# First attention on VectorE: where the NF4 levels stand among the steps of the softmax

## The diff under test

Two levels that VectorE did after the low part of each head's result (`attn_low`) are taken out there. Two come between maximum and division for head 1 and for head 2, and one after the maximum of head 3. The number of levels in a group stays 60: the count left over at the group's end takes up the difference. ScalarE's order is unchanged.

```diff
                 for h in (1, 2, 3):
                     if h > 1:
                         bias_and_max(h - 1)
+                        nf4_levels(2)
                         normalize(h - 1)
                     nf4_levels(6 if h == 2 else 5)
                     attn_low(h - 1)
-                    nf4_levels(2)
                 bias_and_max(3)
+                nf4_levels(1)
                 if is_last(g):
                     for n in range(4):
                         add_last(dve, n)
```

## What the kernel has to compute

```python
score = jnp.einsum('bqhd,bkhd->bhqk', h_q, h_k) + position_bias[None]
score = jnp.where(m, score, -jnp.inf)
score = jnp.where(m, jax.nn.softmax(score, axis=-1), 0.0)
attn = jnp.einsum('bhqk,bkhd->bqhd', score, h_v)
```

```python
normalized = flat / jnp.where(absmax == 0, 1.0, absmax)   # blocks of 64
idx = jnp.searchsorted((NF4_CODE[:-1] + NF4_CODE[1:]) * 0.5, normalized)
return (NF4_CODE[idx] * absmax).reshape(shape)
```

## The kernel as it stood

| what | value |
|---|---|
| median of 3 runs | 1556.19 us |
| profiled execution: its time / its span | 1559.65 us / 1557.7 us |
| TensorE matmul, busy | 1454.6 us (93%) |
| VectorE, busy | 1135.4 us (73%) |
| ScalarE, busy | 858.2 us (55%) |
| GpSimd, busy | 429.2 us (28%) |
| mean granted clock of TensorE | 0.977 |

### Its profile

The page is one execution under the profiler, slowest core; times in us unless marked ns, Lnnn a source line. Parts: engine busy times, 40 slices in busy tenths (PEclk is TensorE's granted clock), DMA queues, the critical chain, the costliest instruction groups (busy, mean ns, idle before and its releaser), DMA issues. The chain is left out here.

```text
span 1557.7 us, 24646 instructions
## 1 busy us (share of the span) xinstructions
PE 1454.6 (93%) x7373; PEld 1212.8 (78%) x7374; DVE 1135.4 (73%) x1835; ACT 858.2 (55%) x2000; POOL 429.2 (28%) x408
## 2 busy tenths in 40 slices
PE   4779999999999999999999998999978999789998
PEld 3657887887888888888878887888766788578877
DVE  7587898889788887888987146685554888777733
ACT  5277477476676666674764342564324888233221
POOL 4323332333343143143333110000005555043300
PEclk8999999999999999999999999999999999989999
DMA  5411210310302212112112003110004442054201
GB/s 172 162 52 48 89 50 31 103 45 20 114 34 66 68 54 69 52 47 88 44 37 74 1 28 127 55 41 1 1 1 108 100 104 76 1 166 124 65 14 41
DMA packets 66138, 100.17 MB, mean 64 GB/s; under 512 B 8679, under 2 KB 33928, under 8 KB 65928
## 3 DMA queue, kind: packets, MB, share of 16 engines
q1 hardware_dynamic: 58300, 84.26, 17.3%
q0 software_dynamic: 2240, 7.34, 1.8%
q10 hardware_dynamic: 5548, 7.94, 1.4%
HBM read 84.62 MB, written 12.80 MB: 63 GB/s over the span
## 5 line engine op out<-in xcount | busy, mean ns | idle before, releaser
L199 DVE SCALAR_TENSOR_TENSOR ncode<-nsign,ncode 128x512 f32<-128x512 bf16 (+1 forms) x462 | 366.1, 793 | 61.2 <-ACT nsign L736 28.2
L736 ACT ACTIVATE nsign<-nnorm 128x512 bf16<-128x512 f32 x420 | 247.5, 626 | 51.6 <-DVE ncode L199 46.5
L668 POOL CAST qk_hi<-raw_qk 128x512 fp32r<-128x512 f32 x62 | 44.9, 724 | 369.3 <-PE pj L941 355.5
L744 ACT ACTIVATE prob<-prob,nmax 128x128 f32<-128x128 f32 x256 | 99.2, 389 | 50.2 <-DVE nmax L856 50.2
L939 PE MATMUL pj<-v_hi,cT_hi 128*128 128x512 f32 x264 | 104.3, 395 | 7.0 <-ACT V L701 7.0
L939 PE MATMUL pj<-cT_hi,qk_hi 128*128 128x512 f32 x256 | 105.9, 414 | 0.3 <-ACT V L701 0.2
L940 PE MATMUL pj<-v_lo,cT_hi 128*128 128x512 f32 x264 | 103.4, 392 | 0.0
L939 PE MATMUL pj<-xT_hi,qk_hi 128*128 128x512 f32 x256 | 101.3, 396 | 0.5 <-ACT V L701 0.5
L941 PE MATMUL pj<-cT_hi,qk_lo 128*128 128x512 f32 x256 | 101.8, 398 | 0.0
L940 PE MATMUL pj<-cT_lo,qk_hi 128*128 128x512 f32 x256 | 101.8, 397 | 0.0
L941 PE MATMUL pj<-v_hi,cT_lo 128*128 128x512 f32 x256 | 100.1, 391 | 0.0
(11 more groups left out here) (250 smaller groups left out, 3778.9 us busy)
## 6 DMA issues: line engine op xcount, KB each, us to landing
raw_qk<-in_wqk SPq DMA_DIRECT2D x31, 512.0 KB, 4.4
raw_o<-in_wo SPq DMA_DIRECT2D x32, 256.0 KB, 2.7
nraw<-in_nf_src POOLq DMA_DIRECT2D x28, 256.0 KB, 4.1
raw_v<-in_wv SPq DMA_DIRECT2D x28, 256.0 KB, 4.5
nf_dq<-nraw ACTq DMA_DIRECT2D x28, 256.0 KB, 2.8
raw<-nf_dq SPq DMA_DIRECT2D x22, 256.0 KB, 2.9
raw_first<-in_gq SPq DMA_DIRECT2D x18, 256.0 KB, 2.8
k1d_hi<-k_dram SPq DMA_DIRECT2D x32, 128.0 KB, 2.6
```

Source lines behind the costliest of these rows:

```text
L199: return dve.scalar_tensor_tensor(code, sign, float(NF4_CODE[k + 1]), code, op0=ALU.min, op1=ALU.max)
L668: pool.tensor_copy(dst, src).then_inc(s_whi, 1)
L736: act.activation(nsign[:, k % 4, :], nnorm[:, c % 2, :], ACT.Sign, bias=-nf4_threshold(lev)).then_inc(s_nsign, 1)
L744: e = act.activation(prob[:, h % 2, tile(b)], prob[:, h % 2, tile(b)], ACT.Exp, bias=nmax[:, h % 2, b:b + 1], accum_out=rsum[:, h % 2, b:b ...
```

## Timing with the edit

Slower: a run takes 0.99% more time than it did.

The changed kernel takes 1573.75 us (median of 5, 1569.35 to 1574.91); the kernel before, measured beside it, 1556.57 us. The ratio is 1.0099, 95% interval 1.0077 to 1.0122: slower by about 1%. The profiled execution took 1573.75 us with a span of 1571.7 us, and the mean granted clock fell from 0.977 to 0.970.

What follows compares the result with a forecast made beforehand. TensorE was taken to bound the stage, stopping only at head 1's and 2's transposes. Three groups at +0.8 us and four between -0.2 and +0.8 us gave +1.6 to +5.6, near +3: 1559.2 us, range 1553.5 to 1564.5.

Steps and rivals of the forecast that it cites:

- The direction: Whole kernel: slower 0.45, within 0.2% 0.42, faster by over 0.2% 0.13; most likely near +3 us.
- the first mechanism: Head 1, ScalarE: sign 32 ahead of the exponentials needs level 28, now behind both maxima; exponentials start 1.2 us later.
- the sum: Seven groups: three at +0.8 us, four between -0.2 and +0.8 us; +1.6 to +5.6 us in all.
- head 2's gain: Transposes of head 2: exponentials start earlier, so TensorE's wait of 0.4 us for VectorE's division goes away.
- a held sign: ScalarE at head 1: sign 32 waits for level 28, done at 347.0 us, and takes 0.63 us before the exponentials.
- Head 1's delay: Transposes of head 1: exponentials 1.2 us later, TensorE waits that much more unless the division gains it back.
- four groups get off cheaply: Head 1's division in about four of seven groups: starting later may escape GpSimd's slowing and spare up to 1 us.
- The way to a faster time: Division escapes the slow half everywhere, head 2 keeps its gain: some 4 us less, 1552 us; faster by over 0.2%: 0.13.

## Review

### Why the prediction was wrong

The prediction was 1559.2 us with a range of 1553.5 to 1564.5; measured were 1573.75 us. The direction and the first mechanism were right. What failed is the sum: it priced the change by a wait of TensorE that grows by at most 0.8 us a group after head 2's gain, and it had no term for the group's end or for the clock.

- **The main cause** is a held sign. ScalarE writes sign 32 ahead of head 1's exponentials, and that sign waits for level 28, which the change put behind both maxima. The prediction said so. Writing that one sign behind the exponentials took three quarters of the loss away: it brought the changed kernel from 1573.75 to 1561.9 us (ratio to the kernel before 1.0025 instead of 1.0099). Putting head 1's two levels back ahead of its maxima gave 1559.6 us, and one of them 1559.75 us.

- **Head 1's delay was mis-sized.** The prediction put it at 1.2 us a group, on waits of 1.9 to 2.4 us, and let four groups get off cheaply, since a later division would escape GpSimd. In the third group the 1.2 us came out: the exponentials were held for 2.6 us, and the two levels taken out ahead of the maxima saved 1.4 us. But VectorE came to the maxima late. Levels 24 to 27 started 0.6 us later and took 5.48 instead of 4.39 us beside GpSimd's splits, 1.7 us that were not in the sum. The two groups that had waited 2.37 us went to 3.60 us, as forecast, but the one of 2.42 us went to 5.06 us. In the four that had waited 1.94 us the division did escape (1.29 us for 2.37 us), and the wait still grew to 3.6 us in three of them and 5.07 us in the fourth. In the two groups of over 5 us, level 28 itself took 1.55 us instead of about 0.8 us. A slow stretch had moved, not vanished.

- **The group's end was left out of the sum.** One more level and the last add now stand ahead of the finish of the last NF4 chunk. ScalarE waits for that finish before it starts the next group, so the next group's first level starts 0.8 us later in the group shown. Only putting that level back brought the changed kernel to 1564.9 us (ratio 1.0041), with sign 32 still held. VectorE's part of the loop, from the first add of the second pair of heads to the next group's head 1 division, was 56.1 us before in most loops, 59.0 us or more after the change, 57.15 us in most loops with the end put back, 56.8 us in most with the sign moved, and 54.7 us in half of the loops with both.

- **The slow clock was left out of the sum.** This is the largest missing term. After the longer wait TensorE ran at half clock for some microseconds (a 128x512 product took 0.63 instead of 0.40 us), in all seven groups, where the kernel before did so in four. Filling the wait with 14 extra products, with the division as late as before the filling, gave 1560.7 us, 13 us less; 10.9 us of that stand in TensorE's part of the loop, from the division back to the add. So the wait itself is nearly paid for by what the change saves elsewhere; most of its price is the clock behind it. The filler also removes half-clock stretches that the kernel before had, so not all 13 us are the change's own. An estimate from the mean granted clock (0.977 over 1557.7 us before, 0.970 over 1571.7 us after) gives it about 11 us at most. These undone parts overlap and don't add up: less delay also means less slow clock. The Trainium skill, "TensorE: Matmul & The Clock Gate", section "HAM oscillation — how this bites in real kernels", describes a matmul loop in which every wait for a DMA drops the clock anew. The trace agrees for waits on VectorE: after 3.6 to 5.07 us in seven groups TensorE's part took 51.3 to 52.7 us, where it is 50.0 us at full clock.

- **Head 2's gain was there and was eaten.** Forecast was 0.4 us a group. The stretch from its scores to those of head 3 went from 16.19 to 15.38 us, 0.8 us a group or 5.7 us in seven. The kernel with head 1 put back kept it and was still 0.15% slower than before: TensorE came round the loop sooner and waited longer at head 1 for VectorE (2.4 us in every group, where four groups had waited 1.94 us), whose part of the loop was 57.8 us there.

- **The way to a faster time** was given as a later division that escapes the slow half everywhere, with head 2's gain kept, for 1552 us. Both came about: each half of head 1's division took 0.68 to 0.69 us in all seven groups, where one half had taken 1.76 us in four, and head 2 gained 0.8 us a group. The time went up all the same, since the division came later by more than it saved: in the third group 2.9 us later, counted from the add where the loop begins, for 1.1 us saved. With both hindrances removed, the held sign and the moved group's end, the kernel took 1556.0 us (ratio 0.9979): the division came earlier than in the changed kernel, and in all seven groups one half of it was slow again (1.76 us) beside GpSimd's splits.

### What to carry to other kernels

Before moving work behind another step, list every wait of the other engine's instruction stream that this work releases: a ring of four sign tiles tied ScalarE's exponentials to a level that nobody needed yet. In a loop over groups, sum the whole chain back to where it began, the remainder that a count pushes to the group's end included. And price a longer TensorE wait with the clock that follows it, not by its length alone.

### What the hardware showed

- A small VectorE product of 128x8 elements, 0.17 us undisturbed, took 1.23 us when it started 0.08 us into a GpSimd subtraction of 1.29 us, and ended within 0.02 us of it. The Trainium skill, "SBUF — State Buffer", section "SBUF: two separate sides", says that a VectorE instruction with two SBUF inputs and a GpSimd instruction that reads SBUF lock each other out of a shared port pair for a whole instruction; these times agree. That this contention eats the gain of the earlier division was read from the traces and not isolated by a run without the splits.
- 14 extra products ahead of each wait made the changed kernel 13 us faster (1573.75 to 1560.67 us), and behind it the clock stayed at 1.00 in six of the seven groups, where it had been at half for a time in all seven.
- A start 0.6 us later became an end 1.7 us later. Counted from the first add of the second pair of heads, GpSimd's split begins at 45.0 us in all loops. Levels 24 to 27 take 4.4 us where they begin at 44.55 us, ahead of it, and 5.3 to 5.5 us where they begin at 45.06 us or later. In the five kernels traced with the moved group's end all 30 loops are of the late kind; in the three with the old end, the kernel before among them, 7 of 18 are. So the moved end makes the late kind the rule, but it is not the only way into it.
